# A gated FFN whose own tiles, gate and first expert weights are prepared inside the GLU stage

## The diff under test

`own_hi`, `own_lo`, the gate, its operands, the ring and the base tile now lie in memory that both stages share. `own_hi` and `own_lo` lie over the GLU's weights `gw_hi` and `gw_lo`. The ring, of seven slots and not five, and the base tile lie over the GLU's inputs `g_hi` and `g_lo`; SyncE fills them once the GLU's last `z` product is done. The statistics, normalisation, turning and split of the own chunks, and the gate's mean and product, stand at the end of the GLU's engine programs. In `mixed_ffn` they are gone. The small operands `gw2`, `gb2`, `b1` and `Tb1` are loaded at the GLU's start. Some small tiles of the FFN lie over others (`tb2` and `gate_T` over `h_hi`, statistics over `gate_sum`).

```diff
+def load_base(eng, s, W1T, W2T, p):
+
+    weight, g, a = piece(p)
+    if weight == 0:
+        rows = W1T[a * 2 * P:(a + 1) * 2 * P, g * PC:(g + 1) * PC]
+    else:
+        rows = W2T[(g * KD + 2 * a) * P:(g * KD + 2 * a + 2) * P, :]
+    eng.dma_start(s.base_w[:, :].rearrange("p (b c) -> p b c", b=2), rows.rearrange("(b p) c -> p b c", p=P)
+                  ).then_inc(s.base_loaded, 16)
+
+
+def load_expert(eng, s, p, e):
+
+    weight, g, a = piece(p)
+    at = (p * E + e) % s.RING
+    eng.dma_start(s.expert[:, at], (s.tw1, s.tw2)[weight][g, a, e]).then_inc(s.expert_loaded[at], 16)
...
+                sp.wait_ge(s.relaid, 16 * 4 * FGROUPS * E)
+                sp.wait_ge(z_ready, NBLK * KD)
+                load_base(sp, s, W1T, W2T, 0)
+                for e in range(s.RING):
+                    load_expert(sp, s, 0, e)
...
+        OWN_AT = ((), (0, 1), (2, 3, 4), (5, 6, 7))
...
+                def turn_own(j):
+
+                    pe.wait_ge(own_ready, j + 1)
+                    if j >= 2:
+                        pe.wait_ge(own_lo_ready, j - 1)
+                    for k in range(KD):
+                        last = nc.tensor.transpose(zp[:, j % 2, 0, k * P:(k + 1) * P], own_n[:, j % 2, k * P:(k + 1) * P],
+                                                   s.ident[:, :])
+                    last.then_inc(own_turned, 1)
+
+                def make_gate():
+
+                    pe.wait_ge(gate_loaded, 16 * 4)
+                    pe.wait_ge(g_step, 3)
+                    for k in range(KD):
+                        last = nc.tensor.matmul(zp[:, 0, 1, 0:E], g_wide[:, k], s.gw2[:, k], start=(k == 0), stop=(k == KD - 1))
+                    last.then_inc(g_made, 1)
...
+                        if b == NBLK + 1:
+                            if i == 0:
+                                pe.wait_ge(th_ready, NBLK * KD)
+                                pe.wait_ge(za_ready, NBLK * KD)
+                            for j in OWN_AT[i]:
+                                turn_own(j)
...
+                make_gate()
...
+                def high_own(j):
+                    act.wait_ge(own_turned, j + 1)
+                    nc.scalar.activation(s.own_hi[:, :, j * P:(j + 1) * P], zp[:, j % 2, 0].rearrange("p (k t) -> p k t", k=KD),
+                                         ACT.Copy).then_inc(own_hi_ready, 1)
...
+                            for j in OWN_AT[i]:
+                                high_own(j)
...
+                def own_variance(j):
+
+                    dve.wait_ge(own_kept, 1 + CH - OWN_CH + j + 1)
+                    nc.vector.bn_stats(sto[:, j], own_x1[:, j]).then_inc(own_stat, 1)
+                    dve.wait_ge(own_stat, j + 1)
+                    hold(dve, dve_held)
+                    nc.vector.bn_aggr(mvo[:, j], sto[:, j]).then_inc(own_aggr, 1)
+                    dve.wait_ge(own_aggr, j + 1)
+                    nc.vector.tensor_scalar(varo[:, j], mvo[:, j, 1:2], EPS, None, ALU.add).then_inc(own_var, 1)
+
+                def normalise_own(j):
+
+                    dve.wait_ge(own_root, j + 1)
+                    if j >= 2:
+                        dve.wait_ge(own_turned, j - 1)
+                    nc.vector.tensor_scalar(own_n[:, j % 2], own_x1[:, j], mvo[:, j, 0:1], rstdo[:, j], ALU.subtract,
+                                            ALU.mult).then_inc(own_ready, 1)
+
+                def low_own(j):
+                    toks = slice(j * P, (j + 1) * P)
+                    dve.wait_ge(own_hi_ready, j + 1)
+                    nc.vector.tensor_tensor(s.own_lo[:, :, toks], zp[:, j % 2, 0].rearrange("p (k t) -> p k t", k=KD),
+                                            s.own_hi[:, :, toks].bitcast(F32), ALU.subtract).then_inc(own_lo_ready, 1)
+
+                own_variance(0)
+                own_variance(1)
+                normalise_own(0)
+                own_variance(2)
+                normalise_own(1)
+                for j in range(3, OWN_CH):
+                    own_variance(j)
+                for j in range(2, OWN_CH):
+                    low_own(j - 2)
+                    normalise_own(j)
+                dve.wait_ge(h_summed, NBLK * KD)
+                nc.vector.reduce_sum(s.g_mean[:, :], gate_sum[:, :, :], AX_X).then_inc(g_step, 1)
+                dve.wait_ge(g_step, 1)
+                nc.vector.tensor_scalar(s.g_mean[:, :], s.g_mean[:, :], 1.0 / L, None, ALU.mult).then_inc(g_step, 1)
+                dve.wait_ge(g_step, 2)
+                nc.vector.tensor_copy(g_wide, s.g_mean[:, :].unsqueeze(2).to_broadcast([P, KD, P])).then_inc(g_step, 1)
+                for j in range(OWN_CH - 2, OWN_CH):
+                    low_own(j)
+                dve.wait_ge(gate_loaded, 16 * 4)
+                dve.wait_ge(g_made, 1)
+                nc.vector.tensor_tensor(s.gate[:, :], zp[:, 0, 1, 0:E], s.gb2[:, :], ALU.add).then_inc(s.gate_ready, 1)
...
+                for j in range(OWN_CH):
+                    pool.wait_ge(own_var, j + 1)
+                    nc.gpsimd.tensor_tensor(rstdo[:, j], varo[:, j], s.minus_half[:, :], ALU.pow).then_inc(own_root, 1)
...
-        RING = 5
+        RING = s.RING
...
-                sp.wait_ge(s.relaid, 16 * 4 * GROUPS * E)
                 for p in range(PIECES):
 
                     if p:
                         sp.wait_ge(added, add_number(p - 1, 0) + 1)
-                    sp.dma_start(base_w[:, :].rearrange("p (b c) -> p b c", b=2), base_of(p)).then_inc(base_loaded, 16)
+                        load_base(sp, s, W1T, W2T, p)
                     for e in range(E):
                         a = add_number(p, e)
 
                         if a >= RING:
                             sp.wait_ge(added, a - RING + 1)
-                        sp.dma_start(expert[:, a % RING], expert_of(p, e)).then_inc(expert_loaded[a % RING], 16)
+                            load_expert(sp, s, p, e)
...
+        s.RING = 7
+        at = nc.sbuf_base
+        room = sb("room", [P, 8 * D * KD])
+        def put(name, shape, kilobytes, dt=F32):
+            return nc.alloc_sbuf_tensor_at(name, shape, dt, offset=at + 1024 * kilobytes)
+
+        s.gw_hi, s.gw_lo = put("gw_hi", [P, KD, 2 * D], 0, F32R), put("gw_lo", [P, KD, 2 * D], 16, F32R)
+        s.own_hi, s.own_lo = put("own_hi", [P, KD, OWN], 0, F32R), put("own_lo", [P, KD, OWN], 16, F32R)
+        s.g_hi, s.g_lo = put("g_hi", [P, 2, KD, BT], 32, F32R), put("g_lo", [P, 2, KD, BT], 48, F32R)
+        s.expert, s.base_w = put("expert", [P, s.RING, 2 * PC], 32), put("base_w", [P, 2 * PC], 60)
```

More of the change, by code:

```diff
@@ L1034, in _, with piece, glu_and_gate @@
                                ).then_inc(zeros_saved, 16)
-def glu_and_gate(nc, s, x, glu_WT, glu_b, out_WT, out_b, gate_w1T, gate_b1, TW1T, TW2T, own_mask, own_x1, gate_sum):
+def piece(p):
+    return p // 2 % 2, p // 4, p % 2
+def load_base(eng, s, W1T, W2T, p):
[10 more added lines that the diff above has]
+    eng.dma_start(s.expert[:, at], (s.tw1, s.tw2)[weight][g, a, e]).then_inc(s.expert_loaded[at], 16)
+def glu_and_gate(nc, s, x, glu_WT, glu_b, out_WT, out_b, gate_w1T, gate_b1, TW1T, TW2T, own_mask, own_x1, gate_sum,
+                 gate_w2T, gate_b2, W1T, b1, W2T, Tb1T):
     with ExitStack() as ctx:
@@ L1047, in glu_and_gate @@
         YR, XCR = 6, 6
-        gw_hi, gw_lo = sb("gw_hi", [P, KD, 2 * D], F32R), sb("gw_lo", [P, KD, 2 * D], F32R)
+        gw_hi, gw_lo, g_hi, g_lo = s.gw_hi, s.gw_lo, s.g_hi, s.g_lo
         ow_hi, ow_lo = sb("ow_hi", [P, KD, D], F32R), sb("ow_lo", [P, KD, D], F32R)
@@ L1054, in glu_and_gate @@
         g_f = sb("g_f", [P, 2, BT])
-        g_hi, g_lo = sb("g_hi", [P, 2, KD, BT], F32R), sb("g_lo", [P, 2, KD, BT], F32R)
         work = sb("work", [P, 4 * BT + TB * D])
@@ L1066, in glu_and_gate @@
         varc, rstdc = sb("varc", [P, 3, 4, 1]), sb("rstdc", [P, 3, 4, 1])
+        sto, mvo = sb("sto", [P, OWN_CH, 6]), sb("mvo", [P, OWN_CH, 2])
+        varo, rstdo = sb("varo", [P, OWN_CH, 1]), sb("rstdo", [P, OWN_CH, 1])
+        own_n, g_wide = g_f, xnb[:, 0].rearrange("p (k t) -> p k t", k=KD)
         zp = ps("zp", [P, 2, 2, 512])
@@ L1086, in glu_and_gate @@
         dve_held, act_held = sem("dve_held"), sem("act_held")
+        own_stat, own_aggr, own_var, own_root = (sem(f"{n}_own") for n in ("stat", "aggr", "var", "root"))
+        own_ready, own_turned, own_hi_ready, own_lo_ready = (
+            sem(n) for n in ("own_ready", "own_turned", "own_hi_ready", "own_lo_ready"))
+        gate_loaded, g_step, g_made = sem("gate_loaded"), sem("g_step"), sem("g_made")
         glu_stage, stages = work[:, 0:KD * 2 * D].rearrange("p (k n) -> p k n", k=KD), (xc[:, 0:KD], rows[:, :])
@@ L1212, in _ @@
                 act.dma_start(out_bias[:, :], out_b.partition_broadcast(P)).then_inc(bias_loaded, 16)
+                act.dma_start(s.gw2[:, :, :], gate_w2T.rearrange("(k p) e -> p k e", p=P)).then_inc(gate_loaded, 16)
+                act.dma_start(s.gb2[:, :], gate_b2.partition_broadcast(P)).then_inc(gate_loaded, 16)
```

(134 more changed lines are left out.)

## The program it belongs to

```python
x = x + layernorm(attn(layernorm(x)))        # attn: S4D convolution, GLU, output projection; x is 8192 x 512
x = x + layernorm(ffn(layernorm(x)))

def ffn(x):                                  # E = 8 experts, H = 512, F = 2048
    h = relu(x @ gate_w1.T + gate_b1)
    g = (h @ gate_w2.T + gate_b2).mean(axis=tokens)      # 8 numbers
    mW1 = W1 + sum_e g[e] * TW1[e]           # F x H
    mb1 = b1 + g @ Tb1
    mW2 = W2 + sum_e g[e] * TW2[e]           # H x F
    mb2 = b2 + g @ Tb2
    return gelu(x @ mW1.T + mb1) @ mW2.T + mb2
```

## Where the time went without the edit

| what | before |
|---|---|
| time, median of 2 runs | 1934.38 us (1928.5 and 1940.26) |
| the profiled execution: its time | 1933.66 us |
| the profiled execution: span of the slowest core (core 4) | 1931.9 us |
| spans of the 8 cores | 1899.5 to 1931.9 us |
| TensorE / VectorE / ScalarE / GpSimd busy | 80% / 65% / 44% / 27% of the span |
| FFN stage | from about 1626 us to 1931.9 us |
| loads of expert pieces | 128 of 512 KB, 5.7 us from issue to landing (median) |

### One profiled run, no edit

The page is one execution under the profiler, slowest core; times in us unless marked ns, Lnnn a source line. Parts: engine busy times, 40 slices in busy tenths (PEclk is TensorE's granted clock), DMA queues, the critical chain, the costliest instruction groups (busy, mean ns, idle before and its releaser), DMA issues. The chain is left out here.

```text
span 1931.9 us, 29599 instructions; the slowest of 8 cores (1899.5 to 1931.9 us)
## 1 busy us (share of the span) xinstructions
PE 1546.0 (80%) x10181; PEld 1169.8 (61%) x10181; DVE 1264.1 (65%) x3265; ACT 851.9 (44%) x1860; POOL 529.5 (27%) x671
## 2 busy tenths in 40 slices
PE   3998676566778656387999999999999984387787
PEld 2776555354445333166777777777777773266665
DVE  4888999189171710246676666676667663998995
ACT  5997554346676646542333333333333221222212
POOL 1324555200000000014444444444444441122213
PEclk9998888788888767688999999999999996598989
DMA  3223554467999989876444444444444302799991
GB/s 89 76 73 97 122 137 110 127 148 161 214 214 215 194 200 200 226 185 170 131 131 135 136 133 135 134 134 131 141 139 131 122 1 85 251 299 291 311 327 55
DMA packets 209541, 304.65 MB, mean 158 GB/s; under 512 B 24392, under 2 KB 119368, under 8 KB 209392
## 3 DMA queue, kind: packets, MB, share of 16 engines
q1 hardware_dynamic: 155584, 266.65, 50.7%
q10 hardware_dynamic: 52736, 33.75, 6.6%
q0 software_dynamic: 1072, 2.36, 0.5%
HBM read 266.53 MB, written 103.28 MB: 191 GB/s over the span
## 5 line engine op out<-in xcount | busy, mean ns | idle before, releaser
L1438 POOL TENSOR_TENSOR rstdc<-varc,minus_half 128x1 f32<-128x1 f32 x192 | 153.3, 798 | 862.8 <-DVE varc L1302 862.8
L74 PE MATMUL zp<-g_hi,gw_hi 128*128 128x512 f32 x512 | 208.5, 407 | 29.4 <-DVE gw_lo L1401 25.0
L74 PE MATMUL zp<-g_lo,gw_hi 128*128 128x512 f32 x512 | 204.3, 399 | 0.0
L74 PE MATMUL zp<-g_hi,gw_lo 128*128 128x512 f32 x512 | 204.2, 399 | 0.0
L942 ACT ACTIVATE carry<-states 32x126 f32<-32x126 f32 x512 | 158.3, 309 | 39.3 <-DVE states L1013 16.7
L849 PE MATMUL yp<-taps,u 128*64 128x128 f32 x1024 | 147.0, 420 | 35.6 <-DMA taps<-kernel_d 35.6
L1782 DVE SCALAR_TENSOR_TENSOR mixed<-expert,gate,mixed 128x1024 f32<-128x1024 f32 x112 | 163.7, 1462 | 8.9 <-DMA expert<-tw_d 2.3
L1006 DVE TENSOR_TENSOR scan_a<-scan_same,states 128x64 f32<-128x64 f32 x248 | 55.8, 225 | 153.6 <-ACT states L904 145.2
L1247 ACT ACTIVATE hp<-hp,gate_bias 128x512 f32<-128x512 f32 x64 | 42.4, 662 | 253.0 <-PE hp L74 253.0
L1223 ACT ACTIVATE work<-zp,half_bias 128x512 f32<-128x512 f32 x64 | 44.0, 687 | 199.6 <-PE zp L74 199.6
L74 PEld LDWEIGHTS zp<-g_hi,gw_hi 128*128 128x128 f32 x512 | 97.9, 191 | 51.2 <-DVE gw_lo L1401 25.2
(11 more groups left out here) (267 smaller groups left out, 3955.4 us busy)
## 6 DMA issues: line engine op xcount, KB each, us to landing
expert<-tw_d SPq DMA_DIRECT2D x128, 512.0 KB, 5.7
taps<-kernel_d SPq DMA_DIRECT2D x64, 512.0 KB, 10.2
tw_d<-in_TW1T SPq DMA_DIRECT2D x64, 512.0 KB, 6.9
tw_d<-in_TW2T SPq DMA_DIRECT2D x64, 512.0 KB, 7.9
pg_in<-powers_d SPq DMA_DIRECT2D x64, 256.0 KB, 4.9
pg_out<-powers_d SPq DMA_DIRECT2D x128, 128.0 KB, 9.4
y_d<-y_s ACTq DMA_DIRECT2D x32, 512.0 KB, 14.4
y_t<-y_d SPq DMA_DIRECT2D x64, 256.0 KB, 8.2
```

What stands on the lines that cost most here:

```text
L74: done = nc.tensor.matmul(out_, a, b, start=(first and k == 0 and m == 0), stop=(last and k == pairs - 1 and m == 2))
L1438: nc.gpsimd.tensor_tensor(rstdc[:, which, i], varc[:, which, i], s.minus_half[:, :], ALU.pow).then_inc(root[which], 1)
```

## Measured

The edit saved 1.6% of the run time.

| what | before | after |
|---|---|---|
| time, median | 1935.71 us (10 runs, 1925.57 to 1955.78) | 1903.52 us (11 runs, 1898.42 to 1908.51) |
| ratio to the kernel before, 95% interval | | 0.9844 [0.9823, 0.9865] |
| profiled execution: span of the slowest core | 1931.9 us (core 4) | 1906.0 us (core 3) |
| spans of the 8 cores | 1899.5 to 1931.9 us | 1863.9 to 1906.0 us |

The kernel became faster by 1.6%, about 30 us. Ratios leave out executions in which the cores of one die ran at a lower granted clock, so a ratio can differ from the quotient of the medians.

The account below looks back on a forecast made before the run. VectorE and the expert-weight loads were taken to bound the kernel together where the change acts. An earlier last inner group (16 us) and less waiting with seven slots (about 2 us) sum to -18 us: 1916 us, range 1903 to 1930.

Parts of the forecast that it names:

- The opening: FFN's first add to TensorE's first product, 43.6 us before: 16 adds are 21 us, most of the other 22 us go.
- The GLU's tail: End of the GLU, where own tiles need its last x1: ends about 11 us later, at 1637, with the gate ready.
- The first product: TensorE's first product in the FFN, by VectorE's account: near 1664 us, where it started at 1680.99 us before.
- The steady groups: FFN's three groups after the first products: 61.6 us each as before; seven slots take about 2 of 11.1 us waiting.
- The step: Loads set the FFN's pace: 121 transfers, 63.4 MB at about 305 GB/s; last inner group near 1849, not 1865.74: 16 us.
- two accounts: Start of the last inner group: loads give near 1849 us; VectorE's first products near 1664 plus three 61.6 us groups agree.
- the loads' 208 us: Time for the 121 expert transfers not yet in memory, 63.4 MB at about 305 GB/s, before the last inner products.
- The 66 us behind the last inner group: From the last inner group's start, 1865.74 us before, to the kernel's end: the 66 us stay.
- The way to a slower end: TensorE at half clock among waits for own tiles stretches the tail by 35 us: about 1941 us; slower by over 2%: 0.02.

## Afterwards

### Why the prediction was right in its direction and short in its size

The forecast was 1916 us, 18 us less than before; the measured time is 1903.5 us, with a ratio of 0.9844, which is 30 us less. It lies half a microsecond inside the stated range of 1903 to 1930 us.

**The main cause is the shorter road from the GLU's last own work to the FFN's first product.** The road is the time from VectorE's last split of a block's activations in the GLU (`x2_lo`) to the end of the 2nd mixed and split weight piece; it consists of the GLU's tail, up to the first add of an expert piece, and the opening. It took 72.6 us before and 53.4 us after (medians of the eight cores). With the own tiles and the first loads both put back where they were, and all else as changed, it took 72.0 us and the ratio was 0.9925. So these two moves are about half of the gain in time, 16 us. The medians of the road give 19 us, and the slowest core, which sets the time, 16 us (73.0 to 57.2 us). The rest are 7 us (9 on the slowest core) that two more ring slots give in the steady groups, which are the twelve pieces between the 2nd and the 14th, and about 6 us that the placement of the GLU's inputs gives (by the ratio's interval 2 to 10 us).

- **The opening, said to go from 43.6 to 27 us: right in its mechanism, 5 us short on the slowest core.** It took 42.9 us before and 28.6 us after in the median. On the slowest core it took 32.2 us, and VectorE waited 4.3 us for expert loads in it, a wait that the 27 us did not hold. With the own tiles alone put back the opening took 44.0 us.
- **The GLU's tail, said to grow by 11 us and to give back all that the gate's move saves: wrong, 5 us too dear.** It was expected to end at 1637 us, and the first add came at 1631.56 us on the slowest core. In place of 11 us about 6 were added: from the last hidden sum to the first add the gate takes 2.8 us, its operands having been loaded long before, and the own tiles cost 3.4 us, since the tail takes 25.0 us with them and 21.6 us with them put back. Their 18 us of VectorE work fit into the 18.6 us in which it had waited for the hidden products, and it loses only 5.8 us among them to ScalarE's copies.
- **The first product, forecast for 1664 us: it came at 1663.81 us on the slowest core, and that was luck.** The tail was 5.4 us shorter than expected and the opening 5.2 us longer, and the two errors cancelled.
- **The steady groups, "three groups of 61.6 us as before", with 2 us off for the slots: the mechanism was named and sized at less than a third.** They took 182.9 us before and 176.0 us after. With five slots in the changed kernel they took 182.6 us again and the ratio was 0.9896; VectorE waited 12.3 us for experts there and 1.9 us with seven slots. On the slowest core of the profiled execution nearly all that the forecast lacks is here: the last inner group started at 1840.24 us and not near 1848 (that execution took 1907.8 us, 4 more than the median). The step took 305 GB/s for what the loads can do. That is what five loads in flight brought (306 GB/s over the groups before); with seven they moved 317 to 339 GB/s by window and 323 over the groups, and VectorE's own pace became the limit: it was busy for 47.95 of the 50 us from 1750 to 1800. That two accounts gave the same 1849 us, the loads' and VectorE's, was no support for either, since both held a rate that the ring had set. Nor do they agree so well: the loads' 208 us, counted from the tail's end at 1637 us, end at 1845.
- **The GLU's blocks, on which the prediction said nothing: missed.** They went from 47.4 to 47.1 us. The kernel before with `g_hi` and `g_lo` placed behind `gw_hi` and `gw_lo` (which also shifts what lies behind them), and no other edit, had the same 47.1 us and a ratio of 0.9967, about 6 us. On the slowest core of the profiled execution this hardly shows, as that core came to its first GLU block 3 us later than the slowest core before.
- **The 66 us behind the last inner group: right**, 65.8 us after on the slowest core.
- **The way to a slower end, half clock through the tail:** the granted clock was 0.50 in the ten microseconds around the last `x2_lo`, as in the same window before, then 0.90 in the next ten and 1.00 from 1620 to 1632 us, though TensorE waited 3.5 us for own tiles in the tail. It did not happen.

Road 19 us, groups 7, placement 6: 32 us by stages, against 30 us by the ratio, whose interval is 4 us to either side. These are shares by stretch and not by step of the change. By step, each put back alone, the own tiles are worth 0.0065 of the ratio (13 us), the two slots 0.0052 (10 us), of which about 5 us lie in the road, and the early loads 0.0049 (9 us); the intervals of these ratios are 4 to 7 us to either side, so the order of the three is not shown. They do not add up, as own tiles and early loads help each other. The gate's move was not put back alone.

On the loads: the page "DMA: Bandwidth & Descriptors" of the Trainium skill, in its section "Rules for kernel authors", advises to issue a load early, compute, and wait for it late. The trace agrees: with own tiles among the adds and late loads the first add came 28.3 us behind the last `x2_lo`, with early loads 21.6 us. The same page of the Trainium skill, in its section "Bandwidth", gives about 358 GB/s for a core when both cores of an HBM domain stream; the windows read here lie below that: with seven slots the highest is 339 GB/s, from 1660 to 1700 us with the DMA engines busy all the time, and with five slots they lie between 286 and 318 GB/s once TensorE's products run.

### What to carry to other kernels

A stretch whose busiest engine is at 88% and whose DMA share is at 93% is not proven to be at the limit of either: if the engine's waits are all for loads, change the number of loads in flight first, since two more slots gave 3.6% of the stretch. Work that an engine does in idle time is to be priced by what it adds to the chain (3.4 us here) and not by its length (18 us). Early loads are worth most once the engine that consumes them has nothing else to do: they shortened the road by 11.0 us with the own tiles moved away, and by 6.5 us with the own tiles between the adds. When tiles are moved in memory, compare the mean times of instructions that the change does not touch.

### What the runs showed of the hardware that was not expected

Where matrix operands lie in memory changed the duration of the same products. With only `g_hi` and `g_lo` (and what lies behind them) moved, 1,536 products became 3 to 5 ns shorter in the mean (407, 399 and 399 ns against 404, 395 and 394), while products of other operands stayed at 402 to 403 ns, and a block of 47.4 us became one of 47.1 us on each of the eight cores. Why is open; no run separated the addresses.

The loads' rate followed the number of slots, 297 GB/s with five and 317 with seven in the same window, while each load took longer to land (8.8 us in the median with seven; with five 5.7 us in the kernel before and 6.8 us in the changed one). The DMA share had already read 0.93 with five.
